# Decoder layer with two attentions: fills in pieces, scores and transposed probabilities in one of four head banks, the cross mask added by VectorE

## The chip, the cores and the metric

One NeuronCore of a Trainium2 chip runs the whole kernel as one program. The metric is the device time of one execution in microseconds (us); lower is better. The engines are named as in the profile: PE (TensorE; PEld is its weight load), DVE (VectorE), ACT (ScalarE), POOL (GpSimd), SP (SyncE, which here only issues transfers).

## The reference

A post-norm decoder layer on 16 sequences of 256 rows, width 512, 16 heads of 32, all in float32: causal self attention on a layer norm of x, cross attention whose keys and values come from a context, then 8 experts that each pick their 512 best rows. Cut to what the change touches:

```python
def _L0_attn_ref(x, ln_w, ln_b, wq, wk, wv, wo):
    y = _layernorm(x, ln_w, ln_b)
    q, k, v = ...                                   # einsum of y with wq, wk, wv, 16 heads
    scores = einsum('bhse,bhte->bhst', q, k) / sqrt(HEAD) + causal
    out = einsum(softmax(scores), v) @ wo
    return out + x
def _L0_xattn_ref(values, keys, queries, mask, Wq, Wk, Wv, Wo, bo):
    ...                                             # one 32x32 Wq, Wk, Wv for all heads
    energy = einsum('nqhd,nkhd->nhqk', q, k)
    energy = where(mask == 0, -1e+20, energy)
    out = einsum(softmax(energy / sqrt(E), axis=3), v) @ Wo.T + bo
    return out
x = _layernorm(x + _L0_attn_ref(x, ...))
x = _layernorm(x + _L0_xattn_ref(ctx, ctx, x, mask, ...))
x = _layernorm(x + _L0_ffn_ref(x, ...))             # router softmax, top_k of rows, two matmuls per expert
```

## The kernel before, in words

`attention_phase` runs a software pipeline over the 16 sequences, and `expert_phase` (L941 on, untouched) does the experts behind it. Body i of the pipeline has two slots of 16 steps. In step p of the first slot ("self") head p of the self attention of sequence i is worked on; in step p of the second slot ("cross") head p of the cross attention of sequence i-1. Bodies -1 to 2 and 15 to 17 are written out, with parts left out at the ends; bodies 3 to 14 are a hardware loop. Each engine has its own in-order program, written step by step, and semaphores join them. A body below is also called an iteration.

**A head.** In PE's step p, in this order (`slot` of the PE block): `scores` of head p+2 (two matmuls of 256 columns, L408; before them, for a cross head, the mask as one bf16 matmul of an identity with `maskb`, 512 columns, L405; behind them, for a self head, two small causal matmuls, L412); in every fourth step `spread_sums` (L451, the inverted row sums spread out); `transpose_probs` of head p (4 transposes, or 3 for a self head, L425); the fill of the step; in every fourth step `weigh` (L442, probabilities times values for four heads). In DVE's step p: `row_max` of head p+1 (L606 cross, L609 and L610 self), `normalize` every fourth step (L628), `copy_probs` of head p-1 where it isn't ACT's (L618), `invert`, the step's fill work. In ACT's step p: `exponentiate` head p (L754), `copy_probs` of head p-1 where `on_act` says so (L763), `copy_spread` every fourth step (L769, it waits for that step's `spread_sums`), the step's fill work.

**Banks.** PSUM has eight banks. Three rotate for scores (`scp`), two for transposed probabilities (`ptp`), one is for the weighted values (`orp`), two for fills (`fp`). `scores` of a head waits until the head three before it has been exponentiated, `transpose_probs` until the head two before it has been copied out.

**Fills.** These are the rest of the attention's matmuls, each put into one step and given a bank in turn (`FILLS`): `kx0`, `kx1` (cross keys), `x1t0`, `x1t1` (x after the first norm, transposed), `wox0`, `wox1` (cross output projection), `vx0`, `vx1`, `x2t0`, `x2t1`, `logit` in the first slot (steps 0, 1, 2, 3, 7, 8, 9, 10, 13, 14, 15), and `yt0`, `yt1`, `q0`, `q1`, `k0`, `k1`, `wo0`, `wo1`, `v0`, `v1` in the second (steps 0, 1, 4, 5, 6, 7, 9, 10, 12, 14).

**Stacks.** Scores are computed from operands that hold a high and a low part under each other. `stack` on SP builds them by transfers from SBUF to SBUF, each 32 partitions to 32 partitions, 128 KB: 16 for the q side and 16 for the k side of the next self attention (sources `qp`, `kp`), as many for the cross one (`kp`, `xt`). The transfers of the q side wait for the DVE step that empties `q1`, those of the k side for the one that empties `k1`, and stand behind those of q in SP's queue. `scores` of the next self attention's head 0 stands in step 14 of the second slot and waits for all 32.

**POOL** widens the sums, takes the roots of the layer norms (`ln_root`), splits y and the context, and adds the bias (`x1res`), in the order of its `body`.

## Time and profile before

| | |
|---|---|
| runs, us | 2332.59, 2336.21, 2341.34 (median 2336.21) |
| the profiled execution | 2335.0 us, its span 2333.3 us |
| attention phase | to about 1450 us of the span |
| PE busy | 2038.2 us (87%) |
| DVE, ACT, POOL busy | 1248.4, 1084.9, 376.1 us |
| mean granted clock of PE | 0.955 of full speed |

The profile's own time lies 1.2 us under the median of the runs. Its parts are: busy time by engine, the span in slices with PE's granted clock, groups of instructions with their mean duration and what ended the idle time before them, waits, and a timeline. A matmul's end is modelled, so that matmuls overlap in the rows; how long one takes PE is seen from start to start.

### The profile page before, as it was taken

How to read it: one execution, taken by the hardware profiler on the slowest of the kernel's cores; microseconds unless marked ns; L12 is line 12 of the kernel's file. 1: busy time of each engine (PE TensorE's matmuls, PEld its weight loads, DVE VectorE, ACT ScalarE, POOL GpSimd, SP SyncE). 2: the span in 40 equal slices, each digit the busy share in tenths (PEclk: the TensorE clock that was granted, in tenths of full speed). 3: DMA queues.
4: the chain of work that ended last, by engine and by line, in shares of the span. 5: the costliest groups of instructions: out<-in, count | busy, mean ns of one | idle time of the engine just before them, and what ended most of it. 6: DMA issues, size and time to landing. Idle time of an engine off the chain costs nothing. (4 is left out here: it accounts for less than half of the span.)

```text
span 2333.3 us, 42178 instructions
## 1 busy us (share of the span) xinstructions
PE 2038.2 (87%) x13311; PEld 1523.3 (65%) x13311; DVE 1248.4 (54%) x2790; ACT 1084.9 (46%) x3081; POOL 376.1 (16%) x476
## 2 busy tenths in 40 slices
PE   3769989989989999998998986159999999999996
PEld 3546666666765665666666654048787887887884
DVE  1355555566556556556556564654544435444466
ACT  2345564565555555556456543013444434434442
POOL 1111121211111111112121110010101101101033
PEclk9889999999999999999999998569999999999998
DMA  5354555546456456455554632213324423243274
GB/s 159 81 143 110 150 130 131 136 122 148 118 133 160 106 139 154 108 146 144 123 142 122 139 90 68 81 73 109 98 88 130 148 90 119 83 140 121 90 242 177
DMA packets 202249, 290.98 MB, mean 125 GB/s; under 512 B 22088, under 2 KB 159688, under 8 KB 193608
## 3 DMA queue, kind: packets, MB, share of 16 engines
q1 hardware_dynamic: 194952, 272.32, 42.6%
q0 software_dynamic: 7232, 17.83, 2.9%
q8 instruction: 36, 0.59, 0.1%
q14 instruction: 29, 0.24, 0.0%
HBM read 122.16 MB, written 33.69 MB: 67 GB/s over the span
## 5 line engine op out<-in xcount | busy, mean ns | idle before, releaser
L754 ACT ACTIVATE pr<-scores,nmax 128x256 f32<-128x256 f32 (+1 forms) x1024 | 449.8, 451 | 162.6 <-DVE nmax L610 93.6
L425 PE MATMUL probsT<-ident,pr 128*128 128x128 f32 x1792 | 291.8, 280 | 103.1 <-ACT pr L754 101.4
L618 DVE COPY pt<-probsT 128x512 f32<-128x512 f32 (+1 forms) x320 | 201.8, 631 | 185.4 <-PE outT L442 170.2
L425 PEld LDWEIGHTS probsT<-ident,pr 128*128 128x128 f32 x1792 | 199.1, 141 | 134.1 <-ACT pr L754 96.4
L1477 ACT ACTIVATE h<-h,b1t 128x512 f32<-128x512 f32 x128 | 88.1, 688 | 402.8 <-PE h L1224 401.0
L1364 DVE TENSOR_TENSOR h_lo<-h,h_hi 128x512 fp32r<-128x512 f32 x128 | 88.7, 693 | 331.1 <-ACT h_hi L1481 331.1
L606 DVE TENSOR_REDUCE nmax<-scores 128x2 f32<-128x512 f32 x256 | 174.4, 681 | 73.3 <-PE scores L408 73.0
L754 ACT ACTIVATION_READ_ACCUMULATOR pr<-scores,nmax 128x1 f32 x1024 | 211.5, 207 | 0.0
L1194 PE MATMUL y<-w_hi,h_hi 128*128 128x512 f32 x512 | 205.6, 402 | 0.5
L1224 PE MATMUL h<-fxt_hi,w_hi 128*128 128x512 f32 x512 | 200.9, 392 | 1.4 <-DVE fxt_lo L1353 1.4
L1224 PE MATMUL h<-fxt_lo,w_hi 128*128 128x512 f32 x512 | 199.9, 391 | 0.0
L1224 PE MATMUL h<-fxt_hi,w_lo 128*128 128x512 f32 x512 | 199.9, 390 | 0.0
L1194 PE MATMUL y<-w_hi,h_lo 128*128 128x512 f32 x512 | 199.8, 390 | 0.0
L1194 PE MATMUL y<-w_lo,h_hi 128*128 128x512 f32 x512 | 199.5, 390 | 0.0
L886 POOL COPY rspread<-rinv 128x256 f32<-128x256 f32 x128 | 53.4, 417 | 864.5 <-DVE rinv L622 864.5
L408 PE MATMUL scores<-ks_self,qs_self 128*128 128x256 f32 x512 | 133.5, 342 | 21.4 <-DMA ks_self<-kp_lo 21.2
L408 PE MATMUL scores<-ks_cross,qs_cross 128*128 128x256 f32 x512 | 152.0, 378 | 0.0
L763 ACT COPY pt<-probsT 128x384 f32<-128x384 f32 (+1 forms) x192 | 99.8, 520 | 80.4 <-PE probsT L425 80.3
L464 PE MATMUL fill<-wox,ot_cross 128*128 128x512 f32 x256 | 129.0, 653 | 1.3 <-DVE ot_cross L628 0.9
L563 PE MATMUL fill<-wv,xtf 128*128 128x512 f32 x256 | 120.2, 614 | 0.0
L1522 POOL DMA_INDIRECT xin<-x_rows,nidx x32 | 42.8, 1337 | 464.8 <-DVE nrv L1332 457.5
L408 PEld LDWEIGHTS scores<-ks_self,qs_self 128*128 128x128 f32 x512 | 79.8, 191 | 54.6 <-issue 39.8
(228 smaller groups left out, 4248.3 us busy)
## 6 DMA issues: line engine op xcount, KB each, us to landing
w1raw<-in_w SPq DMA_DIRECT2D x32, 1024.0 KB, 5.4
w2raw<-in_w SPq DMA_DIRECT2D x32, 1024.0 KB, 4.9
qs_self<-qp_hi SPq DMA_DIRECT2D x128, 128.0 KB, 2.5
qs_self<-qp_lo SPq DMA_DIRECT2D x128, 128.0 KB, 2.5
ks_self<-kp_hi SPq DMA_DIRECT2D x128, 128.0 KB, 2.6
ks_self<-kp_lo SPq DMA_DIRECT2D x128, 128.0 KB, 2.8
ks_cross<-kp_hi SPq DMA_DIRECT2D x128, 128.0 KB, 2.6
ks_cross<-kp_lo SPq DMA_DIRECT2D x128, 128.0 KB, 2.7
```

What stands on the lines that cost most here:

```text
L408: last = nc.tensor.matmul(s[:, t * T:(t + 1) * T], qs[kind][:, h, t * P:(t + 1) * P], ks[kind][:, h, :], start=kind == "self" and t == 0, ...
L425: last = nc.tensor.transpose(ptp[h % 2][:, col:col + P], pr[h % 2][:, t * T + k * P:t * T + (k + 1) * P], ident[:])
L464: last = nc.tensor.matmul(ps[:, :], ot[kind][:, c, t * P:(t + 1) * P], w[:, c, :], start=c == 0, stop=c == C - 1)
L563: last = nc.tensor.matmul(ps[:, :], xtf[:, c, t * P:(t + 1) * P], wv[:, c, :], start=c == 0, stop=c == C - 1)
L606: last = nc.vector.tensor_reduce(nmax[:, h, :], s[:, :].rearrange("p (t k) -> p t k", t=TT), AX.X, ALU.max, negate=True)
L618: nc.vector.tensor_copy(pt[h % HG][:, 0:w], ptp[h % 2][:, 0:w]).then_inc(copied[h % 2], 1)
L754: last = nc.scalar.activation(pr[h % 2][:, t * T:t * T + w], score_bank(kind, h)[:, t * T:t * T + w], ACT.Exp, bias=nmax[:, h, t:t + 1], a ...
L763: nc.scalar.copy(pt[h % HG][:, 0:w], ptp[1][:, 0:w]).then_inc(copied[1], 1)
L1194: last = nc.tensor.matmul(yp[s][:, :], hp[k][a][:, s * P:(s + 1) * P], w2[g % 2][x][:, m, :], start=f == 0 and n == 0, stop=f == FC - 1 an ...
L1224: last = nc.tensor.matmul(hps[k][:, :], w1[g % 2][a][:, c, m * P:(m + 1) * P], xt[x][:, c, :], start=c == 0 and n == 0, stop=c == C - 1 an ...
L1364: nc.vector.tensor_tensor(hp[f % 2][1][:], h[:, :], hp[f % 2][0][:].bitcast(F32), ALU.subtract).then_inc(h_split, 1)
L1477: nc.scalar.activation(h[:, :], hps[f % 2][:, :], ACT.Gelu_apprx_tanh, bias=b1t[:, e, f:f + 1]).then_inc(gelu, 1)
```

## The change

It has five parts.

- Fills are divided into pieces and laid over the steps of both slots: `wox0` over steps 5 to 7 of the first slot, `wox1` over 8 to 10, `q0` over 1 to 3 of the second slot, `q1` over 4 to 6, `k0` over 6 to 8, `k1` over 9 and 10, `wo0` over 11 to 13, `wo1` over 13 to 15, `v1` over step 15 and steps 1 to 3 of the next body, `v0` and `yt` go into the first slot, `x1t` to steps 4 and 5. `add_x1` of the second half, with its statistics and the norm, goes to DVE's steps 0 and 2 of the next body.
- One bank holds a head from its scores to its transposed probabilities, and four such banks rotate (`hb`). `scores` of a head therefore waits until the head four before it has been copied out. A third fill bank is free by that.
- The mask matmul goes. DVE adds `maskb` to the scores in its maximum pass: two `tensor_tensor_reduce`, one for each half, which write the masked scores back and give the minimum of the negated scores; the cross weights are negated and the exponential takes scale -1.
- `qs` and `ks` are laid out so that each partition's 4 KB of a stack transfer are contiguous (rows of 1 KB before).
- POOL splits y in the first slot and adds `x1res` behind its last `widen` of it.

```diff
-FILLS = [(n, p, k % 2, how) for k, (n, p, how) in enumerate([
...
+FILLS = [
+    ("kx0", "prep", 0, "split"), ("kx1", "prep", 1, "split"),
...
-        qs = {k: sb(f"qs_{k}", [P, H, T], F32R) for k in ("self", "cross")}
+        qs = {k: sb(f"qs_{k}", [P, HG, C, T], F32R) for k in ("self", "cross")}
...
-        scp = [ctx.enter_context(nc.psum_tensor(f"scores{k}", [P, 512], F32)) for k in range(3)]
-        ptp = [ctx.enter_context(nc.psum_tensor(f"probsT{k}", [P, 512], F32)) for k in range(2)]
+        hb = [ctx.enter_context(nc.psum_tensor(f"head{k}", [P, 512], F32)) for k in range(HG)]
...
-        fp = [ctx.enter_context(nc.psum_tensor(f"fill{k}", [P, 512], F32)) for k in range(2)]
+        fp = [ctx.enter_context(nc.psum_tensor(f"fill{k}", [P, 512], F32)) for k in range(3)]
...
                             sp.dma_start(
-                                dst[HD * j:HD * (j + 1), :, :].rearrange("p (c g) q -> p c g q", g=HG)[:, :, g, :].bitcast(F32),
+                                dst[HD * j:HD * (j + 1), g, :, :].bitcast(F32),
...
-                wait(pe, exped, turn_before(i, kind, h))
-                if kind == "cross":
-                    nc.tensor.matmul(s[:, :], identb[:], maskb[:, :, :].rearrange("p t k -> p (t k)"),
-                                     start=True, stop=False, skip_group_check=True)
+                four_back = (i, kind, h - HG) if h >= HG else at(i, kind, h - HG)
+                if four_back:
+                    act = on_act(*four_back[1:])
+                    pe.wait_ge(copied[act], copies_by(act, *four_back))
...
+            def projection(i, name, quarters):
+
+                w, k = {"q": wq, "k": wk}[name[0]], int(name[1])
+                ps, is_full = fill_bank(i, name, 0 in quarters)
                 for m in range(2):
                     o = (2 * k + m) * P
                     for c in range(C):
+                        if 2 * m + c // 2 not in quarters:
+                            continue
...
+                    if p in (6, 7, 8):
+                        projection(i, "k0", ((0,), (1, 2), (3,))[p - 6])
+                    if p in (9, 10):
+                        projection(i, "k1", ((0, 1), (2, 3))[p - 9])
...
-                    last = nc.vector.tensor_reduce(nmax[:, h, :], s[:, :].rearrange("p (t k) -> p t k", t=TT), AX.X, ALU.max,
-                                                   negate=True)
+                    for t in range(TT):
+                        part = s[:, t * T:(t + 1) * T]
+                        last = nc.vector.tensor_tensor_reduce(out=part, in0=part, in1=maskb[:, t, :], scale=1.0, scalar=TOP,
+                                                              op0=ALU.add, op1=ALU.min, accum_out=nmax[:, h, t:t + 1])
...
             def fill_first(i, p):
                 have = parts(i)
+                if p == 0 and has_use(i - 1, "wo1"):
+                    add_x1(i - 1, 1)
+                    was_emptied(dve, i - 1, "wo1")
+                    ln_stats("x1", x1, i - 1, 1)
                 if p in (1, 2) and have["prep"]:
                     low_pair(i, "kx", p - 1, kp)
...
+                if p == 2 and has_use(i - 1, "wo1"):
+                    ln_apply("x1", x1, i - 1)
...
+            def split_y(i, k):
+
+                if k == 0 and have_prep(i):
+                    hold(pool, stacked["cross"], i * 2 * HG * HG * 16)
+                was_emptied(pool, i, f"yt{k}")
...
                 if have["self"]:
                     widen(i, "self", 1)
+                if have["qkv"]:
+                    split_y(i, 0)
+                if have["self"]:
+                    widen(i, "self", 2)
+                if have["post"]:
+                    ln_root("x2", i - 2)
+                if have["qkv"]:
+                    split_y(i, 1)
```

The first place is PE's program between the last piece of `k1` and the scores that need the stacks (`ks_self`). Before, at the end of `k1` (step 7) and from step 12 on, with the mask rows among them:

```order
L491 MATMUL fill<-xt_hi,wk_lo 128x256
L405 MATMUL scores<-maskb,identb 128x512
L408 MATMUL scores<-ks_cross,qs_cross 128x256 x2
...
L464 MATMUL fill<-wo,ot_self 128x512 x4
...
L464 MATMUL fill<-wo,ot_self 128x512 x4
...
L563 MATMUL fill<-wv,xtf 128x512 x4
...
L408 MATMUL scores<-ks_self,qs_self 128x256 x2
```

The same place now, from the last row of `k1` (step 10) to the scores of step 14; rows of heads between are left out:

```order
L492 MATMUL fill<-xt_hi,wk_lo 128x256
...
L461 MATMUL fill<-wo,ot_self 128x512 x2
...
L461 MATMUL fill<-wo,ot_self 128x512
...
L461 MATMUL fill<-wo,ot_self 128x512
...
L461 MATMUL fill<-wo,ot_self 128x512
L400 ISA
L404 REGISTER_ALU
L406 MATMUL head<-ks_self,qs_self 128x256 x2
```

Twelve fill matmuls (`wo0`, `wo1`, `v0`) and six head steps (8 to 13) stood between the two; now it is five fill matmuls and three head steps (11 to 13).

The second place is DVE's program in the first steps of the loop's first slot. Before, steps 0 to 3 (`kp_lo` is the low part of `kx`):

```order
L618 COPY pt<-probsT 128x512
L622 RECIPROCAL rinv<-sums 128x8
...
L676 TENSOR_SCALAR maskb<-maskraw 128x256
...
L643 TENSOR_TENSOR kp_lo<-fill,kp_hi 128x512
...
L643 TENSOR_TENSOR kp_lo<-fill,kp_hi 128x512
...
L628 TENSOR_TENSOR ot_cross<-outT,rsb 128x256
L618 COPY pt<-probsT 128x384
```

The same steps now (`x<-fill` with its statistics is `add_x1` of the second half, in step 0; the two `TENSOR_SCALAR x` are `ln_apply`, in step 2):

```order
L654 COPY pt<-head 128x512
L658 RECIPROCAL rinv<-sums 128x8
L155 ISA
L688 SCALAR_TENSOR_TENSOR x<-x,fill 128x512
L667 BN_STATS stats_x<-x 128x6
...
L679 TENSOR_TENSOR kp_lo<-fill,kp_hi 128x512
L674 TENSOR_SCALAR x<-x,mv_x,rstd_x 128x512 x2
...
L645 TENSOR_REDUCE nmax<-head 128x1
L646 TENSOR_REDUCE nmax<-head 128x1
...
L664 TENSOR_TENSOR ot_cross<-outT,rsb 128x256
L654 COPY pt<-head 128x384
```

DVE's work on x after the self output projection now stands between the maxima of heads 1 to 4 and ahead of the copy of head 2, the last row; before it stood in steps 10 to 14 of the second slot.

The third place is DVE's maximum of a cross head in the second slot. Before, one row, with the copy and the low part of a step behind it:

```order
L606 TENSOR_REDUCE nmax<-scores 128x2
L618 COPY pt<-probsT 128x512
L622 RECIPROCAL rinv<-sums 128x8
...
L643 TENSOR_TENSOR kp_lo<-fill,kp_hi 128x512
...
L606 TENSOR_REDUCE nmax<-scores 128x2
```

Now four rows: the ISA rows with inputs are the `tensor_tensor_reduce`, those without read out its result:

```order
L641 ISA head,nmax<-head,maskb 128x256
L641 ISA nmax 128x1
L641 ISA head,nmax<-head,maskb 128x256
L641 ISA nmax 128x1
L654 COPY pt<-head 128x512
```

One instruction on DVE for each cross head has become four, and PE's mask row is gone.

## Rows read from the trace of the kernel before

**Rows 1.** Stretches of one body and within it: PE, PEld, DVE, ACT, POOL busy, PEclk, DMA share, GB/s

```profile
633.79:718.87 85.08, 78.30 (x568) 55.79 (x566) 50.30 (x118) 47.06 (x168) 16.04 (x23) 0.98 0.54 133
738.90:743.20 4.30, 4.23 (x9) 2.19 (x10) 1.94 (x6) 2.21 (x10) 0.40 (x1) 0.61 0.87 197
697.00:717.00 20.00, 20.00 (x116) 12.78 (x118) 10.94 (x21) 8.02 (x29) 2.20 (x5) 1.00 0.88 200
```

**Rows 2.** Waits of PE from 634.20 to 718.87: us in total, times, longest

```profile
PE probsT L425 <- ACT pr L754: 6.5, 8, 1.4
```

**Rows 3.** Timeline of PE, `wox0` and `wox1`: start, us

```profile
739.66 4.89 PE L464 MATMUL fill<-wox,ot_cross 128*128 128x512 f32 x8
...
745.09 3.60 PE L464 MATMUL fill<-wox,ot_cross 128*128 128x512 f32 x8
```

**Rows 4.** Timeline of PE, one light cross step

```profile
712.24 0.38 PE L405 MATMUL scores<-maskb,identb 128*128 128x512 bf16 x1
...
712.70 0.60 PE L425 MATMUL probsT<-ident,pr 128*128 128x128 f32 x4
```

**Rows 5.** Timeline of PE, ACT and DVE, end of `k1`

```profile
700.24 0.28 PE L491 MATMUL fill<-xt_lo,wk_hi 128*128 128x256 f32 x1
700.35 0.28 PE L491 MATMUL fill<-xt_hi,wk_lo 128*128 128x256 f32 x1
...
700.67 0.59 ACT L773 CAST kp_hi<-fill 128x512 fp32r<-128x512 f32 x1 [2.23 <-PE fill L491]
...
701.29 0.69 DVE L643 TENSOR_TENSOR kp_lo<-fill,kp_hi 128x512 fp32r<-128x512 f32 x1 [1.74 <-ACT kp_hi L773]
```

**Rows 6.** Timeline of SP's queue, the self stack

```profile
695.33 2.58 SPq L339 DMA_DIRECT2D qs_self<-qp_hi  x4
...
705.97 5.13 SPq L339 DMA_DIRECT2D ks_self<-kp_hi  x8
711.15 5.16 SPq L339 DMA_DIRECT2D ks_self<-kp_lo  x8
```

**Rows 7.** Timeline of PE, end and start of the wait for that stack

```profile
692.65 0.28 PE L491 MATMUL fill<-xt_hi,wq_lo 128*128 128x256 f32 x1
...
718.87 0.50 PE L408 MATMUL scores<-ks_self,qs_self 128*128 128x256 f32 x2
```

**Rows 8.** Timeline of SP's queue, a 128 KB load to 128 partitions

```profile
640.66 0.34 SPq L347 DMA_DIRECT2D maskraw<-in_mask  x1
```

**Rows 9.** Groups of DVE by form, whole span: busy us, mean ns, idle before

```profile
L606 DVE TENSOR_REDUCE nmax<-scores 128x2 f32<-128x512 f32 x256 | 174.4, 681 | 73.3 <-PE scores L408 73.0
L618 DVE COPY pt<-probsT 128x384 f32<-128x384 f32 x128 | 70.3, 550 | 76.0 <-PE outT L442 75.1 <-PE probsT L425 0.8
L638 DVE TENSOR_SCALAR x<-x,mv_x,rstd_x 128x512 f32<-128x512 f32 x64 | 46.6, 769 | 4.3 <-POOL rstd_x L880 4.3
L1276 DVE TENSOR_SCALAR_CACHE_REDUCE hits<-probt,cand 128x256 bf16<-128x256 f32 x70 | 28.8, 475 | 0.3
L628 DVE TENSOR_TENSOR ot_cross<-outT,rsb 128x256 f32<-128x256 f32 x64 | 26.5, 414 | 3.1 <-ACT rsb L769 3.0
L1276 DVE DVE_READ_ACCUMULATOR hits<-probt,cand 128x1 bf16 x70 | 5.9, 85 | 0.0
L1299 DVE TENSOR_TENSOR_SCAN rank<-ties,zero 128x256 f32<-128x256 f32 x1 | 0.7, 691 | 0.0
```

**Rows 10.** Timeline of ACT, a spread copy

```profile
729.73 0.37 ACT L769 COPY rsb<-outT 128x256 f32<-128x256 f32 x1 [0.81 <-PE outT L451]
```

**Rows 11.** Groups of POOL, 600 to 1200 us

```profile
L921 POOL TENSOR_TENSOR xt_lo<-xtf,xt_hi 128x512 fp32r<-128x512 f32 x15 | 19.1, 1275 | 2.2
```

**Rows 12.** Waits of PE from 60 to 240 us

```profile
PE scores L408 <- DMA ks_self<-kp_lo: 20.6, 3, 10.6
...
PE scores L405 <- DMA qs_cross<-xt_lo: 6.9, 1, 6.9
```

**Rows 13.** The stretch behind that 6.9 us wait, columns as rows 1

```profile
166.00:170.00 4.00, 4.00 (x24) 3.73 (x22) 2.84 (x6) 2.99 (x13) 0.40 (x1) 0.65 0.43 168
```

More of the change, by code:

```diff
@@ L130, in heads_before, with on_act, copies_by @@
     return i * (2 * H // per) - (H // per if kind == "self" else 0)
+def on_act(kind, h):
+    return h % 4 == 1 if kind == "cross" else h % 2 == 1
+def copies_by(act, i, kind, h):
+    if isinstance(i, int):
+        slots = {k: sum(parts(j)[k] for j in range(FIRST, i)) for k in ("self", "cross")}
+        slots["self"] += kind == "cross" and parts(i)["self"]
+    else:
+        slots = {"self": i + (kind == "cross"), "cross": i - 1}
+    each = {k: sum(on_act(k, j) == act for j in range(H)) for k in slots}
+    return (slots["self"] * each["self"] + slots["cross"] * each["cross"]
+            + sum(on_act(kind, j) == act for j in range(h + 1)))
 def wait(eng, sem, n):
@@ L521, in fill_first @@
+                if have["post"]:
+                    if p == 5:
                         pe.wait_ge(normed, heads_before(i, "self", HG))
[L522 to L530 removed]
@@ L531, in fill_first @@
-                if p in (13, 14) and have["post"]:
-                    if p == 13:
-                        pe.wait_ge(done["x2"], (i - 1) * TT)
-                    transpose_chunks(i, f"x2t{p - 13}", x2, p - 13)
-                if p == 15 and have["post"]:
-                    ps, is_full = fill_bank(i, "logit")
-                    was_emptied(pe, i, "x2t0")
-                    was_emptied(pe, i, "x2t1")
-                    for c in range(C):
-                        last = nc.tensor.matmul(ps[0:E, 0:T], ws[:, c, :], xtf[:, c, :], start=c == 0, stop=c == C - 1)
-                    last.then_inc(is_full, 1)
+                    if p in (5, 6, 7):
+                        out_projection(i, "wox0", "cross", 0, ((0,), (1,), (2, 3))[p - 5])
@@ L555, in fill_second @@
-                if p in (9, 10) and have["wo"]:
-                    if p == 9:
-                        pe.wait_ge(normed, heads_before(i, "self", HG) + G)
-                    out_projection(i, f"wo{p - 9}", "self", p - 9)
-                if p in (12, 14) and have["qkv"]:
-                    t = (p - 12) // 2
-                    ps, is_full = fill_bank(i, f"v{t}")
-                    for c in range(C):
-                        last = nc.tensor.matmul(ps[:, :], xtf[:, c, t * P:(t + 1) * P], wv[:, c, :],
-                                                start=c == 0, stop=c == C - 1)
-                    last.then_inc(is_full, 1)
@@ new lines, in fill_second @@
+                if have["wo"]:
+                    if p == 11:
+                        pe.wait_ge(normed, heads_before(i, "self", HG) + G)
+                    if p in (11, 12, 13):
+                        out_projection(i, "wo0", "self", 0, ((0, 1), (2,), (3,))[p - 11])
+                    if p in (13, 14, 15):
+                        out_projection(i, "wo1", "self", 1, ((0,), (1, 2), (3,))[p - 13])
+                if p == 15 and have["qkv"]:
+                    value_projection(i, 1, (0,))
@@ L703, in slot @@
+                if p == 15 and have["wo"]:
+                    was_emptied(dve, i, "wo0")
+                    ln_stats("x1", x1, i, 0)
             def slot(i, kind, filler):
@@ L893, in body @@
                     widen(i - 1, "cross", G - 1)
+                if has_use(i - 1, "wo1"):
+                    ln_root("x1", i - 1)
                 if have["self"]:
```

364 lines of the change are left out of this document (188 added, 176 removed).

## The prediction

> **What bounds the kernel now.** First the table by engine, then one body of the loop, then PE's waits, then the timeline. The expert phase is 883 us of the span and isn't touched, so all is decided in the attention phase. From one body's first self score to the next it takes 85.1 us, in which PE is busy 78.3, DVE 50.3 and ACT 47.1 [rows 1]: PE bounds it. What PE waits for is one thing: transposes wait for ACT's exponential, 6.5 us in 8 pieces of up to 1.4 us [rows 2]. They lie in steps without a fill. Behind such waits the granted clock falls: 0.61 in a stretch of 4.3 us [rows 1], one output projection takes 4.89 us where the next takes 3.60 [rows 3]. At half speed (1.2 instead of 2.4 GHz) for 0.39 x 4.3 x 2 = 3.4 us, that costs 1.7 us in a body.
>
> The third thing is hidden today. SP's queue for the self stack starts at 695.33, 2.4 us behind the end of `q1` (692.93) [rows 6, 7]. The k side starts at 705.97, though `k1` was full at 700.63 and its low part done at 701.98, 1.35 us later [rows 5, 6]: it stands behind the q side. Its last transfer has been issued at 716.31, and the scores that need it start at 718.87, 2.56 us later [rows 6, 7]. So 18.2 us lie between the end of `k1` and those scores, and PE fills them with `wo0`, `wo1` and `v0`. There is almost no spare: the stack arrives just when PE does.
>
> **The change part by part.**
>
> *The mask matmul.* From its start to the transposes of a light step are 0.46 us [rows 4], two 256-column matmuls follow each other at 0.11 to 0.12 us [rows 5], so the mask costs 0.46 - 0.24 = 0.22 us (not the 0.38 of its row, which overlaps). 16 heads: -3.5 us.
>
> *Even fills.* They can remove the 6.5 us of waits and the 1.7 us of slow clock. Work left in a body: 85.1 - 3.5 - 6.5 - 1.7 = 73.4 us, which keeps small losses that no row names. Extra starts of pieces are inside its error.
>
> *The maximum pass.* `tensor_tensor_reduce` isn't in the trace. Nearest rows for 256 columns: 0.41 us for a two-input operation that reads PSUM, 0.475 us for one with an accumulator, and 0.085 us to read that out [rows 9]. I take 2 x (0.45 + 0.085) = 1.07 us against 0.68, +6.2 us of DVE in a body. Lower bound 1.0. Upper bound, if it runs as slowly as the scan, 2 x (0.69 + 0.085) = 1.55. With 1.07, DVE has about 56 us of work in a body, and in no step of the second slot does it need more than 2.9 us for long, while PE's steps there take 2.1 to 2.9 and scores run two steps ahead. It is hidden by that; at 1.55 it is not (below). A gain is excluded.
>
> *Scores wait for the copy four heads back.* That is new. I walk through the first slot from the start of its step 0, with PE's steps from starts in the timeline. Step 2 starts at 5.05. ACT's spread copy (0.37) waits for the spread in that step at 5.7, the high part of `kx1` (0.59) stands behind it, and DVE's low part (0.69) ends at 7.5 [rows 5, 10]. Then DVE does the moved norm of x, 2 x 0.77, to 9.05, the maximum of head 4 (0.7), `normalize` (0.41) and the copy of head 2 (0.55), to 10.7 [rows 9]. PE wants scores of head 6 at 8.6 and needs that copy: 2.1 us of stall. DVE stays late until step 8, where I count another 0.3.
>
> *POOL's order.* `split_y` now waits in the first slot for the cross stack, with `ln_root` of x2 behind it, and DVE's `ln_apply` of x2 (step 13) behind that, and behind this the maximum of head 15. The cross stack's k side starts at 7.6 and takes 9.8 us, its q side 9.8 more (16 transfers each, price below) to 27.5, landed at 30.1. The split's cast and subtraction (1.28) [rows 11] take about 2, the widening and the root another 2: 34.1. Two halves of the norm, the maximum and the exponential: 37.3. PE is at that transpose at about 36.0, so 1.3, and with the next head's 0.3 I count 1.6 us. First slot: 2.1 + 0.3 + 1.6 = 4.0 us. Bounds: 0, if ACT and DVE run further ahead than I walk them, and 6.
>
> *The self stack.* Now `k1` ends in step 10 and the scores stand in step 14. Between them are five of the fill matmuls that stand four to a 3.60 us row (0.86 each from start to start), three head steps at 0.7 and one `weigh` at 1.0: 7.5 us [rows 3, 4] (18.2 before). `q1` ends 10.0 us ahead of `k1` (48 matmuls of `k0` and `k1` at 0.12, four head steps, one `weigh`, one spread). What does a transfer cost? Now 0.645 us each for 128 KB [rows 6], with the DMA engines 88% busy at 200 GB/s [rows 1], in rows of 1 KB. Rows of 4 KB can at the least save the gaps, 0.645 x 0.88 = 0.57. The other end is 0.34, a load of as much to 128 partitions [rows 8]. I take 0.61, close to what it is now, because the engines are full already and the same 32 partitions are written. Then the q side starts 2.4 behind `q1` and ends at 12.2, the k side starts 0.25 later, 2.45 behind the end of `k1`, ends 9.8 later and lands after another 2.56: 14.8. PE stands from 7.5 to 14.8: +7.3 us in every body. At 0.645 it is 8.4, at 0.57 6.2, at 0.37 3.2.
>
> The rule for this is in the Trainium skill, SBUF — State Buffer, section "Door 1: The DMA port swizzle": 32 neighbouring partitions reach only 8 of 16 ports, 27.2 GB/s each. By it (an estimate) 131 KB take 0.60 us whatever the length of a row, and the body would come out 0.3 us shorter than by my 0.61; the 200 GB/s of rows 1 stand just under its 218.
>
> *The clock.* A wait of 6.9 us for a stack is followed by a stretch of 4 us with 0.65 [rows 12, 13], which costs 0.35 x 4.0 = 1.4, with the rest of it before 166 about 1.6 us.
>
> *Sum of a body:* 73.4 + 4.0 + 7.3 + 1.6 = 86.3, +1.2 us. 13 bodies (2 to 14) have all parts: +16. At the ends: PE waits for the self stack 20.6 us in the first three bodies already [rows 12], and `v0` (3.60 [rows 3]) now stands ahead of `q0` there, and at the end `wo1` is full five steps later with its norm behind it. The work there is no longer hidden; +8 us, an estimate (0 to 15). 2335.0 + 24 = 2359; the runs' median lies 1.2 above the profile's own time: **2360 us**.
>
> **The rivals.**
>
> *A. As above*, 2360; by the bounds of the transfer (0.57 to 0.645) and of the first slot, 2330 to 2400. For it: the queue's rows. Against it: nothing in the trace shows how a 4 KB row runs between two sets of 32 partitions.
>
> *B. Longer rows make the stacks fast* (the other side: faster). If a transfer takes 0.37, the k side lands 2.2 + 16 x 0.37 + 2.56 = 10.7 behind `k1`, stall 3.2. The cross stack is early, which leaves 2.4 in the first slot, and 0.5 of clock: 73.4 + 3.2 + 2.4 + 0.5 = 79.5, 13 x -5.6 = -73, +5 at the ends: 2270. For it: the load in rows 8, the same bytes in half the time. Against it: that load goes to 128 partitions. It decides from about 0.55 us down; there the body gets shorter than 85.1.
>
> *C. DVE becomes the bound* in the second slot. At 1.55 us for a maximum it has 0.48 x 16 = 7.7 us more; its work from step 1 to 10 then exceeds PE's, `k1` gets later, and about 3 us of it show: +39, 2400. For it: four instructions where one was, in place in PSUM. Against it: the 0.41 and 0.475 of rows 9.
>
> *D. The stack is late, but the first slot runs without stalls*: 73.4 + 7.3 + 1.6 = 82.3, 13 x -2.8 = -36, +8 at the ends: 2308. For it: ACT and DVE have more than 25 us idle in a body. Against it: they work in order, and the norm stands right ahead of the copy.
>
> **How the numbers follow.** A 0.50, B 0.26, C 0.09, D 0.15. Half a per cent (2324 to 2348) is about what a measurement can tell from no change. A gives faster 0.02, same 0.12, slower 0.36; B faster 0.25, same 0.01; C slower 0.09; D faster 0.10, same 0.04, slower 0.01. Together faster 0.37, same 0.17, slower 0.46. The range 2265 to 2400 takes in B's value and C's; below it lies the faster part of B, above it half of C and the edge of A. The likeliest case alone: 2330 to 2400.
>
> **What would show it.** No mask rows on PE, and waits of PE for ACT under 3 us in a body (right: even fills work). PE's wait for `ks_self` at 6 to 8 us in every body, with SP's sixteen `ks_self` transfers at 0.57 to 0.64 each (under 0.5 each is B). A wait of PE's scores for DVE's copy of about 2 us in step 4. The reduce of a half at 0.41 to 0.48 (0.69 is C). A granted clock that falls behind the wait for the stack. I am wrong if transfers run faster with longer rows, or if a maximum costs more than 1.3 us.

## The result, and the profile after

The changed kernel takes 2354.8 us (median of 4 runs, 2354.46 to 2355.62), the kernel before 2338.8 beside it on the same chip (2332.59 to 2342.53): a ratio of 1.008 with an interval of 1.0055 to 1.0106, slower by 0.8%. The forecast was 2360. The profiled execution took 2355.0 us, its span 2353.2.

Seven whole bodies in the middle of either kernel, from one first transfer of `qs_self` to the eighth, tell the cost better than one body. The view is the busy time in that stretch, before and then after:

```profile
271.53:865.43 593.90, 546.56 (x3951) 389.38 (x3950) 348.84 (x813) 328.98 (x1171) 109.59 (x154) 0.98 0.54 133
```

```profile
267.64:879.10 611.46, 537.08 (x3839) 381.84 (x3838) 378.83 (x1149) 329.20 (x1171) 107.61 (x154) 0.94 0.53 129
```

A body went from 84.84 to 87.35 us. PE is busy 1.35 less in each (112 fewer matmuls in the seven bodies, the 16 masks of each), idle 3.9 more (10.6, was 6.8), and its clock is granted at 0.94, was 0.98. DVE has 4.3 us more.

What PE waits for in one body, 641 to 727 (total us, times, longest), where before it was ACT alone, 6.5 us in 8 pieces [rows 2]:

```profile
PE head L406 <- DMA ks_self<-kp_lo: 6.5, 1, 6.5
PE head L422 <- ACT pr L805: 2.9, 3, 2.4
PE head L406 <- DVE pt L654: 0.7, 1, 0.7
```

Of the many small waits two of about 0.3 are left, and three single ones stand out: 6.5, 2.4 and 0.7. The first is the self stack. SP's queue in the next body answers to [rows 6]:

```profile
705.11 2.44 SPq L340 DMA_DIRECT2D qs_self<-qp_hi  x4
...
712.68 2.50 SPq L340 DMA_DIRECT2D qs_self<-qp_lo  x4
715.47 4.96 SPq L340 DMA_DIRECT2D ks_self<-kp_hi  x8
720.47 5.04 SPq L340 DMA_DIRECT2D ks_self<-kp_lo  x8
```

The sixteen transfers of the key side end at 725.51, 10.04 us behind their start: 0.627 each (0.645 before). PE's timeline, from the last row of `k1`:

```profile
713.16 0.28 PE L492 MATMUL fill<-xt_hi,wk_lo 128*128 128x256 f32 x1
...
719.51 1.45 PE L461 MATMUL fill<-wo,ot_self 128*128 128x512 f32 x3
727.39 0.79 PE L406 MATMUL head<-ks_self,qs_self 128*128 128x256 f32 x2 [6.43 <-DMA ks_self<-kp_lo]
...
729.49 1.91 PE L461 MATMUL fill<-wo,ot_self 128*128 128x512 f32 x2
```

The scores wait 6.43 us. The rows of an output projection (two for each matmul of the program) start 0.43 us apart ahead of that wait and 0.86 apart behind it: three take 1.45, two take 1.91. The second wait begins on POOL, in the first slot:

```profile
677.96 0.61 POOL L943 CAST xt_hi<-xtf 128x512 fp32r<-128x512 f32 x1 [9.37 <-DMA qs_cross<-xt_lo]
678.72 1.27 POOL L945 TENSOR_TENSOR xt_lo<-xtf,xt_hi 128x512 fp32r<-128x512 f32 x1
...
680.41 0.19 POOL L926 TENSOR_SCALAR vare_x<-mv_x 128x2 f32<-128x2 f32 x1
680.75 0.69 POOL L928 TENSOR_TENSOR rstd_x<-vare_x,half 128x2 f32<-128x2 f32 x1
```

POOL stands 9.37 us before its cast until the cross stack is moved, and has the root of x2 behind it. DVE follows with the two halves of the norm and the maxima of a head:

```profile
681.48 2.23 DVE L674 TENSOR_SCALAR x<-x,mv_x,rstd_x 128x512 f32<-128x512 f32 x2 [2.50 <-POOL rstd_x L928]
683.62 0.28 DVE L645 TENSOR_REDUCE nmax<-head 128x1 f32<-128x128 f32 x1
683.83 0.41 DVE L646 TENSOR_REDUCE nmax<-head 128x1 f32<-128x256 f32 x1
684.16 0.42 DVE L641 CUSTOM_DVE_ANT_0 head<-head,maskb 128x256 f32<-128x256 f32 x1
684.50 0.14 DVE L641 DVE_READ_ACCUMULATOR2_ANT nmax<- 128x1 f32 x1
684.50 0.46 DVE L641 CUSTOM_DVE_ANT_0 head<-head,maskb 128x256 f32<-128x256 f32 x1
684.88 0.14 DVE L641 DVE_READ_ACCUMULATOR2_ANT nmax<- 128x1 f32 x1
```

The last four rows are the new maximum with the mask in it: 684.16 to 685.02, 0.86 us per head. The norm takes 2.23 us here, while POOL runs its second split (681.39 to 683.42). In step 4 of the same slot, where POOL has nothing to do, the same two instructions take 1.00:

```profile
655.33 1.00 DVE L674 TENSOR_SCALAR x<-x,mv_x,rstd_x 128x512 f32<-128x512 f32 x2
```

So about 1.2 of the 2.4 us is the slower norm. That POOL's work slows it is argued from these places, and no run tests it alone.

The clock around the two longer waits, in the view of stretches:

```profile
683.00:690.00 7.00, 4.76 (x35) 4.08 (x36) 4.56 (x19) 4.22 (x16) 3.31 (x4) 0.76 0.00 0
726.00:734.00 8.00, 6.61 (x23) 4.41 (x24) 2.90 (x8) 2.10 (x9) 0.00 (x0) 0.57 0.08 17
```

0.57 is a mean of the two levels, 2.4 and 1.2 GHz: nearly all of that stretch ran at the lower. So a body has two dips.

### The profile page after: what moved, and what is told of

It is laid out like the page before. It is cut to its first block and busy times, and to the rows that moved or that the text cites. A ratio compares the mean times of both kernels' runs of the same rounds, so it can differ in the third digit from the quotient of the medians.

```text
span 2353.2 us, 42438 instructions
## 1 busy us (share of the span) xinstructions
PE 2014.6 (86%) x13055; PEld 1502.7 (64%) x13055; DVE 1310.1 (56%) x3558; ACT 1086.8 (46%) x3081; POOL 371.8 (16%) x476
## 5 line engine op out<-in xcount | busy, mean ns | idle before, releaser
L805 ACT ACTIVATE pr<-head,nmax 128x256 f32<-128x256 f32 (+1 forms) x1024 | 451.4, 454 | 210.7 <-DVE nmax L646 172.1
L422 PE MATMUL head<-ident,pr 128*128 128x128 f32 x1792 | 298.0, 285 | 49.9 <-ACT pr L805 49.6
L406 PE MATMUL head<-ks_self,qs_self 128*128 128x256 f32 x512 | 174.9, 425 | 136.5 <-DMA ks_self<-kp_lo 124.0
L654 DVE COPY pt<-head 128x512 f32<-128x512 f32 (+1 forms) x320 | 202.3, 632 | 127.0 <-PE outT L438 124.2
L406 PEld LDWEIGHTS head<-ks_self,qs_self 128*128 128x128 f32 x512 | 92.9, 203 | 250.4 <-issue 164.4
L422 PEld LDWEIGHTS head<-ident,pr 128*128 128x128 f32 x1792 | 209.9, 145 | 64.4 <-ACT pr L805 64.0
L641 DVE CUSTOM_DVE_ANT_0 head<-head,maskb 128x256 f32<-128x256 f32 x512 | 206.5, 445 | 74.9 <-PE head L406 74.8
L805 ACT ACTIVATION_READ_ACCUMULATOR pr<-head,nmax 128x1 f32 x1024 | 215.1, 210 | 0.0
L461 PE MATMUL fill<-wo,ot_self 128*128 128x512 f32 x256 | 142.1, 674 | 0.0
L406 PE MATMUL head<-ks_cross,qs_cross 128*128 128x256 f32 x512 | 124.3, 325 | 12.8 <-DMA qs_cross<-xt_lo 12.7
```

What stands on the lines that cost most here:

```text
L406: last = nc.tensor.matmul(s[:, t * T:(t + 1) * T], qs[kind][:, h % HG, h // HG, t * P:(t + 1) * P], ks[kind][:, h % HG, h // HG, :], start ...
L422: last = nc.tensor.transpose(hb[h % HG][:, col:col + P], pr[h % 2][:, t * T + k * P:t * T + (k + 1) * P], ident[:])
L461: last = nc.tensor.matmul(ps[:, :], ot[kind][:, c, t * P:(t + 1) * P], w[:, c, :], start=c == 0, stop=c == C - 1)
L641: last = nc.vector.tensor_tensor_reduce(out=part, in0=part, in1=maskb[:, t, :], scale=1.0, scalar=TOP, op0=ALU.add, op1=ALU.min, accum_out ...
L654: nc.vector.tensor_copy(pt[h % HG][:, 0:w], hb[h % HG][:, 0:w]).then_inc(copied[False], 1)
L805: last = nc.scalar.activation(pr[h % 2][:, t * T:t * T + w], hb[h % HG][:, t * T:t * T + w], ACT.Exp, scale=-1.0 if kind == "cross" else 1 ...
```

## The experiments

Twelve kernels, timed in rounds with the kernel before beside them on the same chip. "After" is the changed kernel, and all but the two named `b_` start from it. Gathered from the same view of seven whole bodies, per body (us):

| kernel | time | ratio to before | body | PE busy | PE idle | clock |
|---|---|---|---|---|---|---|
| before | 2335.5 to 2338.8 | 1 | 84.84 | 78.08 | 6.76 | 0.98 |
| after | 2354.8 | 1.008 | 87.35 | 76.73 | 10.63 | 0.94 |
| e_k1_early | 2312.8 | 0.9907 | 84.30 | 75.76 | 8.54 | 0.97 |
| e_pool | 2302.4 | 0.9858 | 83.47 | 75.17 | 8.30 | 0.95 |
| e_rows1k | 2382.3 | 1.0197 | 88.81 | 76.49 | 12.32 | 0.94 |
| e_mask_pe | 2379.9 | 1.0185 | 89.05 | 80.17 | 8.88 | 0.94 |
| e_best | 2240.3 | 0.9583 | 79.30 | 74.69 | 4.61 | 0.98 |
| e_wide | 2165.4 | 0.9274 | 75.53 | 73.08 | 2.45 | 1.00 |
| e_halves | 2280.3 | 0.975 | 82.96 | 75.67 | 7.29 | 0.96 |
| b_mask_dve | 2331.7 | 0.9991 | 83.91 | 75.04 | 8.87 | 0.99 |
| b_rows4k | 2326.1 | 0.9953 | 83.77 | 77.04 | 6.73 | 0.99 |

The three kernels with another order of transfers stand in part 8.

**1. `k1` two steps earlier (e_k1_early).** The work is the same; the output projections are stretched behind `k1`, and the logits and the copies of q and k move up with it.

```diff
...
-                    if p in (6, 7, 8):
-                        projection(i, "k0", ((0,), (1, 2), (3,))[p - 6])
-                    if p in (9, 10):
-                        projection(i, "k1", ((0, 1), (2, 3))[p - 9])
+                    if 1 <= p < 9:
+                        projection(i, ("q0", "q1", "k0", "k1")[(p - 1) // 2], ((0, 1), (2, 3))[(p - 1) % 2])
...
-                    if p in (11, 12, 13):
-                        out_projection(i, "wo0", "self", 0, ((0, 1), (2,), (3,))[p - 11])
-                    if p in (13, 14, 15):
-                        out_projection(i, "wo1", "self", 1, ((0,), (1, 2), (3,))[p - 13])
+                    if p in (9, 10, 11):
+                        out_projection(i, "wo0", "self", 0, ((0, 1), (2,), (3,))[p - 9])
+                    if p in (12, 13, 14, 15):
+                        out_projection(i, "wo1", "self", 1, (p - 12,))
...
```

> The changed kernel with the self stack's sources earlier: q0, q1, k0, k1 over steps 1 to 8 of the second slot, two quarters a step, the logits in steps 1 and 2, wo0 over 9 to 11 and wo1 over 12 to 15. Theory (the stack is late because only 7.5 us of work stand between k1 and the scores that need it): k1 is full two steps, about 4.6 us, earlier, so PE's wait for ks_self falls from 6.4 to about 2 us in a body, one of the two clock dips gets shorter, the body takes 81 to 82 us instead of 86.2, the kernel about 2280 us (2265 to 2300). Rival (another wait takes its place, or SP's queue is late by itself): the wait stays above 5 us or waits for ACT grow by as much, 2340 to 2355.

Measured 2312.8 (interval of the ratio 0.988 to 0.9933): 42 us below the changed kernel, where 75 were expected. The wait became shorter and didn't go (500 to 1200, 8 bodies):

```profile
PE head L406 <- DMA ks_self<-kp_lo: 29.8, 8, 3.8
PE head L422 <- ACT pr L799: 26.0, 30, 2.4
...
PE fill L524 <- ACT qp_hi L822: 4.6, 9, 0.5
```

3.7 in a body against 6.5. The projections moved up, but `wo1` was drawn out to step 15, so only one more fill matmul, two head steps and a `weigh`, about 3 us, came to lie between `k1` and the scores. A wait of 0.5 for ACT's copy of q is new. The theory of the wait stands; my edit put less distance in than I had counted.

**2. POOL's order (e_pool).**

The inner lines of POOL's `body`, without two of its `if` lines:

```diff
   widen(i, "self", 1)
-  split_y(i, 0)
   widen(i, "self", 2)
   if have["post"]: ln_root("x2", i - 2)
+  split_y(i, 0)
   split_y(i, 1)
```

> The changed kernel with POOL's order alone changed in the first slot: the second half of the widening and the root of x2 stand ahead of both halves of split_y, which wait for the cross stack. Theory (PE's wait of 2.4 us in step 15, and the second clock dip behind it, come from the root of x2 behind the cross stack): both go, 3.5 us in a body, about 2310 us (2300 to 2325). Rival (the wait only moves, y is split too late for q0 or the self stack's wait takes it back): 2345 to 2358.

Measured 2302.4 (0.9831 to 0.9884), 52 us below the changed kernel. Waits of PE, 500 to 1200:

```profile
PE head L406 <- DMA ks_self<-kp_lo: 51.8, 8, 6.5
PE head L422 <- ACT pr L805: 6.0, 24, 0.3
```

The self stack is as late as ever, and of the wait for ACT only pieces up to 0.3 are left. Per body, 2.3 us of idle time went, and 1.6 of busy time with the same matmuls: the dip of the clock behind that wait. The place of these three lines cost the change more than the 16 us that it lost.

**3. Rows of 1 KB in the stacks again (e_rows1k)**, so the change without its new layout.

```diff
-  qs = {k: sb(f"qs_{k}", [P, HG, C, T], F32R) for k in ("self", "cross")}      # ks alike
+  qs = {k: sb(f"qs_{k}", [P, H, T], F32R) for k in ("self", "cross")}
```

> The changed kernel with qs and ks in the old layout, rows of 1 KB in the stack transfers. Theory (the 32 partitions bound the transfer, not the length of a row): a transfer takes 0.645 us instead of 0.627, the wait for ks_self grows by 0.3 to 0.6 us in a body, 2359 to 2363 us. Rival (longer rows did bring something that other traffic hid): over 0.7 us for a transfer and more than 2370 us.

Measured 2382.3 (1.0169 to 1.0226): 27 us slower than with 4 KB rows, where 4 to 8 were expected. The transfer did take 0.645 us again (from 726.51 to 736.83, sixteen in 10.32). That goes with the 2359 to 2363 of the expectation; the time is above the 2370 of its rival. Two more places answered:

```profile
726.51 5.13 SPq L340 DMA_DIRECT2D ks_self<-kp_hi  x8
731.68 5.15 SPq L340 DMA_DIRECT2D ks_self<-kp_lo  x8
```

```profile
PE head L406 <- DMA ks_self<-kp_lo: 59.9, 8, 7.8
PE head L422 <- ACT pr L805: 24.4, 24, 2.6
PE outT L447 <- POOL rspread L934: 5.7, 8, 0.9
```

The wait for the self stack is 1.0 longer in a body, not 0.6. The rest is the landing: the scores start at 739.43, 2.60 behind the end of the last transfer, where in the changed kernel it is 1.88 (725.51 to 727.39). The median from issue to landing, here and then in the changed kernel, shows it too; here it grows along the stack, from 2.5 for `qs_self`, and there it is 2.4 throughout:

```profile
ks_self<-kp_lo SPq DMA_DIRECT2D x128, 128.0 KB, 2.8
```

```profile
ks_self<-kp_lo SPq DMA_DIRECT2D x128, 128.0 KB, 2.4
```

POOL, which stands before its cast until the cross stack is moved, now makes PE wait for a spread too, 0.7. The two together are the 1.7 us of idle time in the table. The body is 1.46 longer, 19 us over thirteen bodies; where most of the other 8 lie is open.

**4. The mask on PE again (e_mask_pe).**

```diff
+  if kind == "cross": nc.tensor.matmul(s[:, :], identb[:], maskb[...], start=True, stop=False)
-  nc.vector.tensor_tensor_reduce(out=part, in0=part, in1=maskb[:, t, :], ..., accum_out=nmax[:, h, t:t + 1])
+  nc.vector.tensor_reduce(nmax[:, h, :], s[...], AX.X, ALU.max, negate=True)
```

> The changed kernel with the mask back on PE: one bf16 matmul of 512 columns for each cross head, one tensor_reduce on DVE. Theory (a mask matmul costs PE 0.22 us, and only those between k1 and the waiting scores are hidden by the stack's wait): 13 of 16 count, +2.9 us in a body, 2390 us (2378 to 2400). Rival (PE waits for the stack anyway, so that the mask costs nothing in this kernel): 2352 to 2360.

Measured 2379.9 (1.0155 to 1.0215), at the lower end of the forecast. PE's busy time rises by 3.44 per body, its wait for the self stack falls from 6.5 to 5.3 in a body (500 to 1200). Three of the sixteen masks lie between `k1` and the scores (0.66 us), and the key side starts 1.4 behind `k1` in place of 2.0, since the masks between `q1` and `k1` give the query side more time. The mask in VectorE's pass is worth 25 us here.

```profile
PE head L411 <- DMA ks_self<-kp_lo: 42.3, 8, 5.3
```

**5. The two parts alone, put into the kernel before (b_mask_dve, b_rows4k).** The same edits the other way round, each into the kernel before.

> The kernel before with one part of the change: the cross mask added by VectorE in its maximum pass, no mask matmul on TensorE. Theory: TensorE loses 3.5 us of matmuls per body. In the kernel before the fill stands in whole blocks and the steps without any are bound by the chain of scores, maximum, exponentials and transposes through two head banks; there the pass that is 0.35 us longer (two of 0.43 us in place of one of 0.55) takes back a part. So a body is 0 to 3 us shorter, and the time 2300 to 2337. Rival: the chain takes back more than it gets: 16 heads by 0.35 us are 5.6 us against 3.5, up to 2 us per body, 2337 to 2365.

Measured 2331.7 (10 runs; 0.9974 to 1.0008): not to be told from no change. The profiled execution was the shortest of them, 2325.3. In it PE's busy time fell by 3.0 per body, and its idle time rose by 2.1:

```profile
PE probsT L423 <- ACT pr L754: 58.8, 66, 1.6
PE scores L406 <- DMA ks_self<-kp_lo: 10.5, 8, 1.6
```

1.3 of that is the self stack. It had almost no spare: before, the scores came 2.56 us behind the end of the last transfer [rows 6, 7], and such rows of 1 KB land 2.60 behind it (part 3). With eight masks fewer between `q1` and the scores, PE is there ahead of it. Only 0.4 is the chain of heads (58.8 against 55.6 in the kernel before, for eight bodies), and another 0.4 stands in no row of waits. The same part that is worth 25 us on the new schedule is worth nothing clear on the old.

> The kernel before with one part of the change: the stacks laid out by group so that each row of a transfer is 4 KB in place of four of 1 KB. Theory: a transfer takes 0.627 us in place of 0.645, so a stack lands 0.6 us earlier; before, the scores came 1.7 us behind the last transfer's issue and stood in front of the other waits, so nothing or up to 0.6 us per body is won: 2328 to 2338. Rival: the row length worked on more than the transfer (taking it out of the changed kernel cost 2.1 us per body, more than its 0.6), so here too 1 to 2 us per body come off: 2310 to 2325.

Measured 2326.1 (9 runs; 0.994 to 0.9966): 11 us, between the two forecasts. PE's idle time is the same (6.73 and 6.76 per body); all of it is in the busy time, at a clock of 0.99 in place of 0.98. The stack lands earlier, but nothing waited for it. Why these bodies dip less is open.

**6. All at once (e_best).** Both edits of 1 and 2, and the output projections packed into steps 9 to 12 so that more work really lies behind `k1`.

```diff
-                if p in (1, 2, 3) and has_use(i - 1, "v1"):
-                    value_projection(i - 1, 1, (p,))
+                if p == 2 and has_use(i - 1, "v1"):
+                    value_projection(i - 1, 1, (3,))
...
+                    if 9 <= p < 13:
+                        out_projection(i, f"wo{(p - 9) // 2}", "self", (p - 9) // 2, ((0, 1), (2, 3))[(p - 9) % 2])
+                if p in (13, 14, 15) and have["qkv"]:
+                    value_projection(i, 1, (p - 13,))
...
```

> The changed kernel with three edits: each projection in two steps (q0 in 1 and 2, q1 in 3 and 4, k0 in 5 and 6, k1 in 7 and 8); the output projections in steps 9 to 12, two pieces of two chunks each, and the four pieces of the values' second half in 13, 14, 15 and in step 2 of the next first slot; and GpSimd widening both spread rows and doing the x2 root ahead of the two high parts. Theory: the wait for the self stack is the distance between k1's copies and the first scores less 20.1 us of transfers. The kernel with only k1 moved still waited 3.7 us, since its second output projection was drawn out to step 15; here three more pieces of fill (about 5 us with the head steps among them) lie ahead of the scores, so that wait falls to 0 to 1.5 us, the clock stays up behind it (1 to 1.5 us), and the 2.4 us of the POOL order are gone as in its own kernel. A body of 86.2 us comes to 77 to 80, and the time to 2240 to 2275. Rival: the new order only moves the load: the fill wait for the q copies of ScalarE and VectorE in the second slot (0.3 us per body when only k1 was moved) grows and the heads of the cross kind wait for VectorE; then a body of 81 to 82, 2290 to 2300, no better than the POOL order alone.

Measured 2240.3 (0.9554 to 0.9611), the lower end of the forecast: 4.2% faster than before, 114 us under the changed kernel, with the same operations. Waits, 500 to 1200 (9 bodies):

```profile
PE head L406 <- DVE pt L646: 14.4, 9, 1.6
PE head L406 <- DMA ks_self<-kp_lo: 11.1, 9, 1.3
```

The stack costs 1.2 in a body. What leads now is DVE's copy of a head's probabilities, in step 4 of the first slot, 1.6. DVE there:

```profile
607.95 0.69 DVE L671 TENSOR_TENSOR kp_lo<-fill,kp_hi 128x512 fp32r<-128x512 f32 x1 [0.79 <-ACT kp_hi L816]
608.55 0.99 DVE L666 TENSOR_SCALAR x<-x,mv_x,rstd_x 128x512 f32<-128x512 f32 x2
...
610.33 0.55 DVE L646 COPY pt<-head 128x384 f32<-128x384 f32 x1
```

It stands 0.79 us before the low part of `kx1`, with the norm behind it, though POOL's root for that norm ended at 605.93. The norm ahead of the low part would be the next step; that wasn't tried. The clock of that body stays up, though PE waits 1.6 and 1.2 us in it:

```profile
599.88:677.40 77.52, 73.42 (x550) 52.23 (x549) 53.37 (x165) 47.02 (x169) 15.68 (x22) 1.00 0.59 146
```

**7. Stack transfers of all partitions (e_wide).** What a transfer is held by was the largest unknown of the prediction. This kernel leaves out the sorting of the rows by group, so its scores are of other products of the same shape.

```diff
-  for j, part in enumerate(order):
-      for g in range(HG): sp.dma_start(dst[HD*j:HD*(j+1), g, :, :], src[part][HD*g:HD*(g+1), :, :])
+  for g, part in enumerate(order): sp.dma_start(dst[:, g, :, :], src[part][:, :, :])
```

> The changed kernel with each side of a stack moved by 4 transfers of 128 partitions (512 KB each) in place of 16 transfers of 32 partitions (128 KB each): the same bytes and the same 4 KB rows. What is left out: the rows of the four groups aren't sorted, so the stacks hold wrong rows and the scores are those of other products of the same shape. Theory: 128 KB in 0.627 us is what a transfer of 32 partitions can reach (about half of the sixteen paths into the memory); with all partitions 512 KB take 1.25 to 1.5 us, each stack lands in 10 to 12 us in place of 20, the wait of 6.5 us before the self scores and the clock behind it go, GpSimd's wait for the cross stack goes with them, and a body falls from 86.2 to 75 to 78 us: 2215 to 2255. Rival: bytes are the limit (about 205 GB/s whatever the shape), so a transfer takes 2.5 us, the wait stays at 6 to 7 us and the time at 2350 to 2360.

Measured 2165.4 (0.9249 to 0.9299), 7.3% under the kernel before and under my 2215. The body came out as expected, 75.5; thirteen of them make 154 of the 189 us under the changed kernel, and the other 35 lie in the first and last bodies, for the experts' phase, from its first `probt` to the end, is as long as ever (859.1 us, 858.1 in the kernel before). The transfers between 700 and 704, and seven bodies:

```profile
700.00:704.00 4.00, 4.00 (x32) 2.18 (x31) 2.56 (x11) 2.23 (x9) 1.45 (x2) 1.00 1.02 407
```

```profile
311.17:839.88 528.71, 511.58 (x3839) 364.57 (x3838) 371.77 (x1149) 328.82 (x1171) 108.06 (x154) 1.00 0.39 149
```

407 GB/s where transfers of 32 partitions ran at about 200. PE's waits, 500 to 1200:

```profile
PE head L419 <- ACT pr L802: 7.8, 30, 0.8
PE head L403 <- DMA ks_self<-kp_lo: 7.2, 9, 0.8
PE head L403 <- DVE pt L651: 6.7, 9, 0.7
```

None is over 0.8 us, and the clock is at 1.00 in these seven bodies: PE is busy 73.08 us in a body, 3.65 less than in the changed kernel with the same matmuls. That is what the clock had cost there.

**8. The order of the transfers (e_order, e_order_dst, e_best_order).** If two transfers in opposite halves of the partitions could run side by side, an order would do what e_wide does with the rows still sorted.

```diff
+  for n in range(HG * HG):
+      m, odd = n // 2, n % 2
+      j, g = m // HG + 2 * odd, (m + 2 * odd) % HG      # e_order_dst: g = m % HG
```

> The changed kernel with the 16 transfers of each side of a stack in another order and nothing else: each is followed by one whose destination and source both lie in the other 64 partitions. The kernel with 128-partition transfers moved 415 GB/s, this one's 32-partition transfers 207. Theory: a transfer of 32 partitions is held by the memory ports of its half, and two of them in opposite halves, both outstanding, share nothing, so the engines slip against each other and the pair takes little longer than one: 0.35 to 0.45 us per transfer, a stack in 11 to 15 us, the wait for the self stack and GpSimd's for the cross stack gone, 2170 to 2230. Rival: the sixteen DMA engines work on one transfer at a time, all held by the same eight ports, so the order changes nothing: 0.62 to 0.63 us, 2350 to 2360.

> The changed kernel with the transfers of a stack ordered so that the destination alternates between the lower and the upper 64 partitions, while source pairs stay in the same rows of the same half (the source moves on after each pair). Theory: reading and writing are both bound by the half that they touch, so an alternating destination alone gives little: 0.55 to 0.63 us per transfer, 2320 to 2360. Rival: only the writes are bound (in the changed kernel the source half alternates every two transfers already and the destination half every eight), so this one gets as much as the full alternation: 0.35 to 0.45 us, 2170 to 2230.

> The kernel with the early k1, the evenly packed output projections and GpSimd's other order (2240), with the transfers of a stack alternating between the halves of the partitions as well. Theory: that kernel still waits 1.2 us per body for the self stack and 1.6 for VectorE's copy in the step where TensorE catches up; with faster transfers the first goes, the second stays: 0.5 to 1.2 us per body, 2222 to 2236. If the order changes nothing for a transfer: 2238 to 2243. Rival: the faster landing lets other work start together and the first-slot waits move: no less than 2240 even with transfers of 0.4 us.

Measured 2355.9 (ratio 1.0068 to 1.0116), 2357.6 (1.0072 to 1.0121) and 2239.7 (0.9568 to 0.9615): nothing, all three. In e_order the sixteen transfers of the query side take 10.05 us as before:

```profile
705.11 4.97 SPq L341 DMA_DIRECT2D qs_self<-qp_hi  x8
710.12 5.04 SPq L341 DMA_DIRECT2D qs_self<-qp_lo  x8
```

So consecutive transfers of this queue don't overlap enough to share the halves. Whether a second queue would wasn't tried.

**9. Which partitions (e_halves).** The same bytes in transfers of other ranges: the key side 32 to 95 (four of 256 KB), then 0 to 31 and 96 to 127 (four of 128 KB each), the query side 0 to 63 and 64 to 127 (eight of 256 KB). The sorting of the rows is left out here too, and each transfer reads and writes the same range.

```diff
+  for lo, hi in ((0, 2), (2, 4)) if dst is qs[kind] else ((1, 3), (0, 1), (3, 4)):
+      for g, part in enumerate(order): sp.dma_start(dst[HD*lo:HD*hi, g, :, :], src[part][HD*lo:HD*hi, :, :])
```

> The changed kernel with the same bytes in transfers of other partition ranges: each query side by 4 transfers of partitions 0 to 63 and 4 of 64 to 127, each key side by 4 of partitions 32 to 95, 4 of 0 to 31 and 4 of 96 to 127; source and destination rows are the same. What is left out: the rows aren't sorted by group, so the stacks hold wrong rows. The two orders of transfers changed nothing (0.63 us each), so it is open what makes 128 KB of 32 partitions take half of what 512 KB of 128 take per byte. Theory (which partitions): a transfer goes at 207 GB/s when its partitions lie in one half of the memory, and at 415 when they lie in both. So 256 KB take 1.25 us for 0 to 63 and for 64 to 127, and 0.63 us for 32 to 95, and 128 KB of 32 partitions 0.63 as before: a query side 10.0 us, a key side 7.5. Rival 1 (how many partitions): 64 partitions go at 300 to 415 GB/s wherever they lie: 0.63 to 0.85 us for all three ranges. Rival 2 (bytes per transfer): 256 KB take 0.8 to 0.9 us wherever they lie. The stack comes 2.5 us earlier by the theory, so the time is 2280 to 2320; by the rivals 5 to 6 us earlier, 2220 to 2260.

Measured 2280.3 (0.9725 to 0.9775), at the forecast's lower end. What the DMA engines moved from 756 to 776, in slices of half a microsecond:

```profile
GB/s 0 0 0 0 123 205 205 172 205 197 180 213 164 221 164 262 320 205 229 197 197 229 180 229 188 221 344 402 393 402 352 205 246 197 205 197 246 180 238 205
```

About 200 for the query side in its two halves, then five slices at 344 to 402 for partitions 32 to 95, then about 200 for 32 partitions at a time. 256 KB are slow in 0 to 63 and fast in 32 to 95, so it is neither the size nor the number of partitions, but whether both halves take part. Whether reading or writing is what holds a transfer stays open. By the Trainium skill, SBUF — State Buffer, section "Door 1: The DMA port swizzle", partitions that differ by 32 share a port and those that differ by 64 don't, so that 0 to 63 reach 8 of the 16 ports, as 0 to 31 do. The trace agrees: 205 GB/s against the 218 of eight ports at its 27.2, and 402 against 435.

## Why the prediction was right, and where it wasn't

The sum of a body was 86.3 us, which was 1.2 over before; measured over seven bodies it is 87.35, 2.5 over. Point by point:

- **The work, 73.4.** Right: e_wide, with the clock at full, has PE busy 73.08. The masks are worth 3.44 of busy time (e_mask_pe; predicted 3.5), and the 6.5 us of small waits did end: pieces up to 0.3 are left, 0.75 in a body (e_pool). Whether the even fills or the four head banks ended them no run tells apart.
- **The self stack, 7.3.** Measured 6.5. The mechanism was right, `k1` ahead of the scores by less than a stack takes, and e_k1_early and e_best shorten the wait with the distance. PE's work behind `k1` (713.44 to 720.96) is the 7.5 us that I counted. The stack took 13.9 behind `k1`, not 14.8: its key side started 2.0 behind (2.45), sixteen transfers took 10.0 (9.8), and the landing took 1.9 (2.56). That 2.56 was read from rows of 1 KB, and e_rows1k shows that rows of 4 KB land 0.7 earlier.
- **The first slot, 4.0.** Near in sum and otherwise divided, so partly by luck: 0.7 for DVE's copy in step 4 (predicted 2.1), 2.4 from POOL's order (predicted 1.6; e_pool takes it away), and about 0.6 in small pieces: 3.7 of waits. In step 4 I had added up row durations, 3.2 us from the end of the low part to the end of the copy; rows of DVE overlap and its norm is short there, and it took 2.2 (655.41 to 657.65). Behind POOL's root the same norm took 2.2 us where I had put 1.5.
- **The maximum pass, hidden.** Right by PE's waits: besides the three single ones only pieces up to 0.3 are left. It takes 0.86 per head, not 1.07, since the accumulator's read lies under the next half; DVE has 4.3 us more in a body, not 6.2.
- **The clock, 1.6. This is the term of the sum that failed**: PE is busy 76.73 where its work is 73.1 at the full clock, so it costs 3.65. I took the price of one dip from the start of the kernel [rows 12, 13], and there are two in a body: I had the wait in POOL's order in the sum and put the clock behind it at nothing. e_pool, which has the first dip alone, is busy 75.17, so the dip behind the stack's wait costs 2.1 (predicted 1.6) and the one behind POOL's 1.6. Work, clock and all of PE's idle time, 73.1 + 3.65 + 10.6, are the 87.35.
- **The ends, +8.** Wrong in sign. The kernels' first and last matmul of a self score (the start times in these rows, before and after):

```profile
L408 PE MATMUL scores<-ks_self,qs_self x512: 274/283/685, 64.3 to 1342.9; 128*128 128x256 f32 x171
```

```profile
L406 PE MATMUL head<-ks_self,qs_self x512: 278/365/1202, 63.8 to 1372.0; 128*128 128x256 f32 x171
```

The last one is 29.1 later and the span 19.9 longer, so what follows is about 9 us shorter, and the first bodies, up to 267.64 (271.53 before), give another 4. The 9 us lie in the attention's last bodies: from the last self score to the experts' first `probt` it is 132.3 us before (to 1475.2) and 122.6 now (to 1494.6), and from there to the end 858.1 and 858.6. What became shorter in those bodies is open.

So 2360 against 2354.8 is partly luck: over 13 bodies the clock cost some 27 us more than forecast and the stack's wait some 10 less, and the ends came out 21 lower. Of the rivals, B asked for a transfer of 0.37 from longer rows; they gave 0.627, and only partitions in both halves give less. C fell with the 0.445 us that a half's reduction takes. D was wrong about the waits, and e_pool shows what it would have been: 2302, near its 2308, though there with the first slot's larger stall alone taken away.

## What to carry to other kernels

Spreading work evenly, here together with four head banks, takes away many small waits, and lays bare the few long chains that the blocks had covered. After such a change look first at what stands behind a transfer (here `k1`, two steps too late) and what stands behind a blocked instruction on a side engine (POOL's root behind a cast that waits for a stack): a few moved lines turned 0.8% slower into 4.2% faster. And price a wait of PE by its length and the slow stretch behind it.

## What the runs showed of the hardware

- A transfer between 32 partitions and 32 others ran at 200 to 209 GB/s, between 64 of one half likewise, and between 64 that lie across the middle, or all 128, at about 400 (344 to 402 in slices, and 407 over 4 us). Rows of 1 KB cost 3% more than rows of 4 KB (0.645 and 0.627 us for 128 KB), and the last transfer landed 0.7 us later (2.60 and 1.88 behind its end).
- Reordering transfers of one queue so that neighbours use opposite halves gave nothing.
- The clock: single waits of 2.4 and 6.5 us in a body, with PE busy on either side, were each followed by a dip (0.76 over 7 us, 0.57 over 8), 3.65 us of a body together. With no wait over 0.8 us there was none (e_wide), nor in a body of e_best with waits of 1.6 and 1.2.
- A reduction with two inputs and 256 columns, one of them in PSUM, takes 0.445 us and writes its result back on the way; its accumulator's read, 0.14, mostly lies under the next one.
- Two halves of a norm on DVE (512 columns each) took 1.00 us while POOL was idle and 2.23 while POOL split y, so a mean of 0.77 for one of them hid both.
